# GpSimd's split of the experts' second biases, moved from the expert phase's begin to the first stage

## The edit

GpSimd's wait for the sixteen transfers and the two instructions of the split move ahead of the retrieval's powers, to stand right behind the zeroing of b2_raw. The work itself, its operands and its semaphores are the same.

```diff
@@ -351,6 +351,12 @@
             pool.memset(lg[:], NO_MATCH).then_inc(rest_ready, 1)
             pool.memset(chosen[:], NO_MATCH).then_inc(rest_ready, 1)
             pool.memset(b2_raw[:], 0.0).then_inc(b2_zeroed, 1)
+            pool.wait_ge(b2_in, 16 * P // E)
+            pool.tensor_scalar(b2_diag[:], b2_raw[:], 1.0, 0.0, ALU.mult, ALU.add).then_inc(b2_high, 1)
+            pool.wait_ge(b2_high, 1)
+            pool.tensor_tensor(b2_diag[2 * TE:, :], b2_raw[2 * TE:, :], b2_diag[2 * TE:, :].bitcast(F32),
+                               ALU.subtract).then_inc(b2_ready, 1)
+            pool.wait_ge(b2_ready, 1)
 
             def piece_rsqrt(ln, p):
                 rsqrt(ln, p, piece_span(p))
@@ -361,12 +367,6 @@
             piece_rsqrt(LZ, 1)
             piece_rsqrt(L1, 0)
             piece_rsqrt(L1, 1)
-            pool.wait_ge(b2_in, 16 * P // E)
-            pool.tensor_scalar(b2_diag[:], b2_raw[:], 1.0, 0.0, ALU.mult, ALU.add).then_inc(b2_high, 1)
-            pool.wait_ge(b2_high, 1)
-            pool.tensor_tensor(b2_diag[2 * TE:, :], b2_raw[2 * TE:, :], b2_diag[2 * TE:, :].bitcast(F32),
-                               ALU.subtract).then_inc(b2_ready, 1)
-            pool.wait_ge(b2_ready, 1)
```

## The computation

```python
# memory: keys, values, one AdamW step on W1, W2, then retrieval
grads = jax.grad(loss_fn)(params)
retrieved = _lmm(new_params, queries)
x = x + _layernorm(retrieved)
# experts
z = _layernorm(x, ln_g, ln_b)
logits = z @ rW + rb                      # top 2 of 8, renormalised to w
hid = gelu(einsum('bth,ehf->btef', z, W1) + b1)
outs = einsum('btef,efh->bteh', hid, W2) + b2
x = x + _layernorm(x_in + sum(outs * w[..., None], axis=2))
```

## Baseline

| what | before |
|---|---|
| median of 3 runs (lowest, highest) | 181.81 us (181.69, 182.09) |
| the profiled execution: time, span | 181.8 us, 180.0 us |
| TensorE (PE) busy | 169.6 us, 94% |
| VectorE (DVE) busy | 139.9 us, 78% |
| ScalarE (ACT) busy | 96.2 us, 53% |
| GpSimd (POOL) busy | 26.8 us, 15% |
| chain that ended last | PE 76%, DVE 17% |
| mean granted TensorE clock | 0.994 |
| sixteen transfers of the biases: issued | from 13.74 us, for 5.68 us |
| line 1178's instruction on VectorE, four times | 171 ns lowest, 173 ns median, 637 ns highest |
| VectorE's idle time before line 1041's instruction at 30.27 us, for TensorE | 1.72 us |

### One profiled run, no edit

One profiled execution on the slowest core, in us unless ns is written; L12 is line 12 of the kernel. 1 busy time (PEld: TensorE's weight loads), 2 busy tenths in 40 slices (PEclk: granted clock), 3 DMA queues, 4 the chain that ended last, 5 costly groups with the idle time before them and its releaser, 6 DMA issues.

```text
span 180.0 us, 3145 instructions
## 1 busy us (share of the span) xinstructions
PE 169.6 (94%) x1044; PEld 137.5 (76%) x1044; DVE 139.9 (78%) x544; ACT 96.2 (53%) x169; POOL 26.8 (15%) x37
## 2 busy tenths in 40 slices
PE   6888999999999999999999999999999999999970
PEld 6534466667746578988989989999999998999960
DVE  2899996988898879897485699676889765448693
ACT  3159776768463793538348346636336725436511
POOL 2460000000003363240000115000016000002011
PEclk9999999999999999999999999999999999999997
DMA  4992000000000000000000000100000100000101
GB/s 108 314 336 72 6 0 4 0 0 2 0 0 4 0 2 0 4 0 0 4 0 2 0 4 0 58 0 4 2 0 0 64 0 0 0 4 2 58 0 58
DMA packets 3567, 4.99 MB, mean 28 GB/s; under 512 B 352, under 2 KB 2016, under 8 KB 3552
## 3 DMA queue, kind: packets, MB, share of 16 engines
q1 hardware_dynamic: 3552, 4.81, 8.6%
HBM read 3.76 MB, written 1.05 MB: 27 GB/s over the span
## 4 chain that ended last, share of the span: by engine, by line
PE 76%; DVE 17%; issue 2%; DMA 1%; ACT 1%; POOL 0%; DVEq 0%; ACTq 0%
PE bank L389 70%; PE bank L397 4%; DVE stats L951 3%; DVE xnT L1235 2%; DVE xnT L1247 2%; DVE mv L954 1%; DVE xn_tok L964 1%; DMA x_tok<-in_x_dram 1%; DVE vpe L959 1%; DVE gate L1182 1%; DVE xnT L1218 1%; PE bank L589 1%; DVE xnT L1101 1%; DVE xn_tok L1132 1%; DVE h_tok L964 1%
## 5 line engine op out<-in xcount | busy, mean ns | idle before, releaser
L1235 DVE SCALAR_TENSOR_TENSOR xnT<-bank,w_tok,xnT 128x128 f32<-128x128 f32 x112 | 31.5, 344 | 21.4 <-PE bank L389 20.9
L343 POOL TENSOR_TENSOR rstd<-vpe,minus_half 128x4 f32<-128x4 f32 (+1 forms) x25 | 23.3, 938 | 149.4 <-DVE vpe L959 135.7
L389 PE MATMUL bank<-z_hi,fW_hi 128*128 128x512 f32 (+1 forms) x67 | 28.7, 430 | 0.5 <-ACT z_hi L740 0.3
L389 PE MATMUL bank<-z_hi,fW_lo 128*128 128x512 f32 (+1 forms) x67 | 25.4, 381 | 0.0
L389 PE MATMUL bank<-z_lo,fW_hi 128*128 128x512 f32 (+1 forms) x67 | 24.9, 384 | 0.0
L389 PEld LDWEIGHTS bank<-fW_sb,sig 128*128 128x128 f32 x192 | 23.1, 192 | 0.8
L389 PE MATMUL bank<-fW_sb,sig 128*128 128x128 f32 x192 | 23.4, 275 | 0.0
L885 ACT ACTIVATE sig<-bank,early_sb 128x512 f32<-128x512 f32 x24 | 15.9, 685 | 10.3 <-PE bank L389 10.3
L389 PEld LDWEIGHTS bank<-fW_sb,h1T 128*128 128x128 f32 x160 | 19.3, 192 | 1.1 <-issue 0.4
L389 PEld LDWEIGHTS bank<-fW_sb,k_tok 128*128 128x128 f32 x160 | 19.5, 192 | 0.8
L885 ACT ACTIVATE k_tok<-bank,early_sb 128x512 f32<-128x512 f32 x20 | 13.5, 687 | 11.6 <-PE bank L389 11.6
(11 more groups left out here) (146 smaller groups left out, 278.4 us busy)
## 6 DMA issues: line engine op xcount, KB each, us to landing
fW_raw<-in_fW_dram SPq DMA_DIRECT2D x1, 1024.0 KB, 8.7
x_tok<-in_x_dram SPq DMA_DIRECT2D x3, 256.0 KB, 5.3
out_dram<-xn_tok SPq DMA_DIRECT2D x3, 256.0 KB, 2.5
early_sb<-in_early_dram SPq DMA_DIRECT2D x1, 268.0 KB, 3.6
late_sb<-in_late_dram SPq DMA_DIRECT2D x1, 264.0 KB, 5.5
x_tok<-in_x_dram SPq DMA_DIRECT2D x2, 128.0 KB, 2.6
b_raw<-in_late_dram SPq DMA_DIRECT2D x16, 4.0 KB
out_dram<-xn_tok SPq DMA_DIRECT2D x2, 128.0 KB, 1.9
```

Of the source, the lines that this page charges most:

```text
L343: pool.tensor_tensor(rstd[:, ln, where], vpe[:, ln, where], minus_half[:, 0:where.stop - where.start], ALU.pow).then_inc(rstd_ready[ln], 1)
L389: return pe.matmul(out_, lhsT, rhs, start=start, stop=stop)
L1235: last = dve.scalar_tensor_tensor(out=y_tok[:, t, :], in0=bank[Y_BANK[m % len(Y_BANK)]][:, i * P:(i + 1) * P], scalar=w_tok[:, t, e:e + 1] ...
```

## Expected

The prediction took TensorE, almost never idle, as the bound. From 181.81 us it subtracted 0.30 for the removed wait and added 0.05 for the first stage: 181.56, called 181.55 us, range 181.25 to 182.0.

## On the chip

Change in run time: -0.28%.

The kernel after takes 181.37 us (median of 8 runs, 181.15 to 181.45), the kernel before 181.85 us in 8 runs (181.69 to 182.09): a ratio of 0.9972, with a 95% interval of 0.9962 to 0.9983. That is 0.48 us less.

A forecast was written before the change was run, and what follows sets the result against it.

The forecast's parts named there:

- VectorE is held by the split, and pays about 1.6 us: At the old place, GpSimd's two split instructions hold two VectorE instructions of the routing's chain to w_parts, about 1.6 us.
- Of this only TensorE's wait for w_parts counts: At the old place, almost never idle TensorE pays little of VectorE's hold: only its 0.30 us wait for w_parts.
- The removed wait is worth 0.30 us: At the old place, moving the split removes TensorE's wait for w_parts, counted alone as -0.30 us.
- The first stage takes up the new hold; loss 0 to 0.3 us, taken as 0.05: At the new place, up to 1.9 us of hold reach dz2; 1.6 us slack and VectorE's idle 1.72 us absorb it.
- The strongest way to slower: GpSimd and VectorE wait in turn, VectorE falls back 3 us, TensorE loses 1.4 us in the first stage: 182.9 us.

## Review

### Why the prediction was right, and which term was too small

The main cause: while GpSimd ran the split at the expert phase's begin, two small VectorE instructions of the routing that started beside it ended only with it: a 128x8 copy took 0.64 us in place of 0.17, the routing's 128x32 gate 1.30 in place of 0.19. The routing weights w_parts so came 1.55 us later, 1.02 us of that was slack, and TensorE, which sets the time, stood still for the other 0.53 us. The median fell by 0.48 us, from 181.85 to 181.37 us. Seen between starts of matmuls, from sixteen small products ahead of the wait to the next expert's first product behind it, the stretch is 2.34 us long in the kernel before and 1.81 us in the kernel after. With the split run once more at the old place, and b2_diag made early all the same, it was 2.34 us again.

- **VectorE is held by the split, and pays about 1.6 us.** Right: 1.58 us less in the two instructions. GpSimd's busy time alone does not do it: with five of its 128x4 powers in the same place, 5.35 us long, the gate stayed at 0.19 us and TensorE's stretch at 1.81 us.
- **Of this only TensorE's wait for w_parts counts.** Right in kind. With only the split's first instruction there, VectorE was held for 0.46 us, less than the slack, and TensorE had no wait; with one subtraction more than the split, VectorE lost 0.55 us more and TensorE 0.55 us more.
- **The removed wait is worth 0.30 us.** This term was too small: it is 0.53 us. I read the 0.30 us from the idle time ahead of one matmul. That idle time counts from the modelled end of the matmul before it, and a matmul that need not wait starts before that end: after the change the transposition of w_parts started 1.78 us behind the start of sixteen products whose busy time is 1.95 us, so 0.17 us of the wait lay under that end. The idle time ahead of TensorE's load of w_parts as weights, 0.49 us in the kernel before, is nearer to the truth. The last 0.06 us passed between the transposition and the next product, which start 0.03 us apart now and 0.09 us apart behind the wait.
- **The first stage takes up the new hold; loss 0 to 0.3 us, taken as 0.05.** Right, and the loss is none. A hold of up to 1.9 us was feared, against a slack of 1.6 us; it was 1.03 us, since only the subtraction held an instruction. Beside the split's first instruction VectorE ran line 1041's addition, which reads one tensor from PSUM (bank) and kept its 0.69 us. With the split run three times there the product with VectorE's gradient dz2 started 1.06 us late (0.90 us of it shown as idle time) and the kernel took 182.80 us, so the slack is real, not endless.
- **Sum and chances.** 181.55 us was forecast and 181.37 us measured, inside the range of 181.25 to 182.0. With 0.53 and no loss in place of 0.30 and 0.05 the sum is 181.81 - 0.53 = 181.28 us. By the same small term, "within 0.2%" was called likeliest (0.53); the measured gain is 0.28% (0.17 to 0.38%), rather "faster by over 0.2%", which had 0.36.
- **The strongest way to slower did not happen.** VectorE and GpSimd would have had to hold each other in turn for 3 us. GpSimd was held up once, its first instruction taking 1.03 us where it took 0.61 at the old place: it had started while line 993's addition of two SBUF tensors ran on VectorE, and ended 0.48 us behind that. VectorE was held once.

The Trainium skill states in "SBUF — State Buffer", section "SBUF: two separate sides", that VectorE and GpSimd share a pair of SBUF ports as an exclusive lock, held for the whole instruction, and that a VectorE instruction with two SBUF inputs needs it against a GpSimd instruction that reads SBUF. The trace agrees for the split: line 1044's instruction, with both tensors in SBUF, took 1.72 us beside the subtraction, line 1041's, with one of them in PSUM, its 0.69 us beside the first instruction. The 128x8 copy of the routing reads one tensor only, from SBUF, and was held too (0.64 us in place of 0.17); what it says of two inputs does not cover that, and no run here shows why.

### What to carry to other kernels

A small GpSimd instruction is not free because GpSimd is 15% busy: look which VectorE instructions run beside it, and compare each one's longest time with its median (1297 against 194 ns told it here). Put such work where the VectorE chain beside it has slack to its next reader, and size that slack first: here a hold within it cost nothing (0.46 us against a slack of 1.02 us) and what went beyond it counted in full (0.55 us more for VectorE, 0.55 us more for TensorE). To size a wait of TensorE, take the distance between starts of matmuls with and without the wait. The idle time ahead of the matmul was too small here (0.30 us where 0.53 were lost), and that of the weight load can be too large: with the split run three times in the first stage it was 1.72 us, where starts of matmuls lost 1.06.

### What the hardware showed that I had not expected

- GpSimd's 128x4 power does not hold VectorE, though it reads SBUF: with five of them in the split's place the gate took 0.19 us, beside one 64x512 subtraction 1.31 us. By the section of the Trainium skill named above, the gate, with two SBUF inputs, would contend with the power as well; here the measurement decides. Whether the power's operation or its small size spares VectorE was not tested.
- VectorE's match instructions are not held either: 0.15 us each beside the subtraction, while the plain 128x32 comparison behind them took 0.74 us in place of 0.19.
- GpSimd's first instruction was stretched to 1.03 us in the first stage (0.61 at the old place), so the hold goes both ways. With the split run three times there it took 0.99, 0.94 and 0.94 us, and each of these four ended 0.47 to 0.48 us behind the VectorE instruction with two SBUF tensors that had been running.
